# Graph network: where the sum of the edge attributes is taken in the sort stage

### Which function is being tuned?

```python
# x: 3125 x 128, 50000 edges, edge_attr: 50000 x 32
loop = jnp.arange(n)
src = jnp.concatenate([edge_index[0], loop])
dst = jnp.concatenate([edge_index[1], loop])
ea = jnp.concatenate([edge_attr, jnp.broadcast_to(edge_attr.mean(0), (n, 32))], 0)
x_l, x_r = (x @ W_l).reshape(n, H, C), (x @ W_r).reshape(n, H, C)
e = (ea @ W_e).reshape(-1, H, C)
m = leaky_relu(x_l[src] + x_r[dst] + e, 0.2)
alpha = jnp.einsum('ehc,hc->eh', m, att)
# softmax of alpha over the edges of one dst, weighted sum of x_l[src],
# then a feed-forward block, and three further graph layers
```

### What was edited?

The loop on PE gets one float32 matmul for each group: the matrix of ones times the attributes of the group's four tiles (128 columns), added into a PSUM tile of its own over all 104 groups. After the loop DVE reduces this tile, 128 x 128, to 128 x 32 and scales it; the reduction over 128 x 13312 and the matmul behind it are gone. PE waits for the loaded attributes ahead of its loop.

```diff
--- before.py
+++ after.py
@@ -514,12 +514,12 @@
         asum = s.sb("asum", [P, DE])
         place = s.sb("place", [P, 2, G], I32)
         rec = s.sb("rec", [P, 2, G, RW])
-        loaded, summed, meaned = s.sem("loaded"), s.sem("summed"), s.sem("meaned")
+        loaded, summed, added = s.sem("loaded"), s.sem("summed"), s.sem("added")
         recs = s.sem("recs")
         sent = [s.sem(f"sent{p}") for p in range(2)]
         order = Order(s, k, dict(lo=k["lo"][:, 0, :], hi=k["hi"][:, 0, :], mid=k["mid"], midh=k["midh"]), k["base"][:, 0, :])
         hist = Histogram(s, k, {x: k[x][:, 1, :] for x in ("lo", "hi")}, G, k["wpart"])
-        mean = hist.out[:, 2 * NT:2 * NT + DE]
+        total = s.ps("total", [P, G * DE])
         block = s.block()
         n = T // (2 * G)
 
@@ -549,10 +549,10 @@
             order.onehot(v, 0, 0)
             each_ahead(v, n, body)
             hist.bases(v, k["base"][:, 1, :], k["deg_src"][:, :], k["weight_src"][:, :])
-            v.wait_ge(loaded, 16)
-            v.tensor_reduce(asum[:, :], attr[:, :, :].rearrange("p t w -> p w t"), AX.X, ALU.add).then_inc(summed, 1)
-            v.wait_ge(meaned, 1)
-            v.tensor_scalar(k["mean"][:, :], mean, 1.0 / E, None, ALU.mult).then_inc(summed, 1)
+            v.wait_ge(summed, 1)
+            v.tensor_reduce(asum[:, :], total[:, :].rearrange("p (t w) -> p w t", w=DE), AX.X, ALU.add).then_inc(added, 1)
+            v.wait_ge(added, 1)
+            v.tensor_scalar(k["mean"][:, :], asum[:, :], 1.0 / E, None, ALU.mult)
 
         @block.tensor
         def _(pe):
@@ -563,14 +563,17 @@
                         order.prepare(pe, *nxt)
                     if not isinstance(g, int) or g > 0:
                         hist.add(pe, g - 1, 1 - p)
+                    pe.matmul(total[:, :], k["ones"][:, :], attr[:, bass.ds(g * G, G), :].rearrange("p t w -> p (t w)"),
+                              start=False, stop=False, skip_group_check=True)
 
             hist.open(pe)
+            pe.matmul(total[:, :], k["zerob"][:, :], k["zerob"][:, 0:G * DE], start=True, stop=False)
             order.prepare(pe, 0, 0)
+            pe.wait_ge(loaded, 16)
             each_ahead(pe, n, body)
+            pe.matmul(total[:, :], k["zerob"][:, :], k["zerob"][:, 0:G * DE], start=False, stop=True).then_inc(summed, 1)
             hist.add(pe, 2 * n - 1, 1)
             hist.close(pe)
-            pe.wait_ge(summed, 1)
-            pe.matmul(mean, k["ones"][:, :], asum[:, :], start=True, stop=True).then_inc(meaned, 1)
 
         @block.scalar
         def _(act):
```

### Where does the old version spend its time?

The page is one execution under the profiler, slowest core; times in us unless marked ns, Lnnn a source line. Parts: engine busy times, 40 slices in busy tenths (PEclk is TensorE's granted clock), DMA queues, the critical chain, the costliest instruction groups (busy, mean ns, idle before and its releaser), DMA issues. The chain is left out here.

```text
span 3873.9 us, 65733 instructions
## 1 busy us (share of the span) xinstructions
PE 2395.1 (62%) x17241; PEld 1854.6 (48%) x17242; DVE 2512.5 (65%) x7680; ACT 1158.1 (30%) x3456; POOL 1614.7 (42%) x1673
## 2 busy tenths in 40 slices
PE   1333332477777643935986566547777778659498
PEld 1333332355655433833436555536666666535345
DVE  8677777666666668744778777757787775521302
ACT  0666664111111103731006555532222220110100
POOL 0677775277777400000007777726677760000000
PEclk9999999688888766967996666666666668779698
DMA  2100000366665302604761111114445438334142
GB/s 82 43 15 15 14 15 12 83 160 155 154 157 155 99 0 86 196 0 168 303 265 54 52 52 52 52 33 146 147 149 165 147 122 216 86 136 180 74 170 102
DMA packets 421237, 417.44 MB, mean 108 GB/s; under 512 B 99568, under 2 KB 387312, under 8 KB 409488
## 3 DMA queue, kind: packets, MB, share of 16 engines
q1 hardware_dynamic: 311072, 267.76, 21.6%
q0 software_dynamic: 53248, 89.99, 8.3%
q10 hardware_dynamic: 56816, 58.40, 4.3%
HBM read 249.99 MB, written 165.97 MB: 107 GB/s over the span
## 5 line engine op out<-in xcount | busy, mean ns | idle before, releaser
L1790 POOL DMA_INDIRECT rel_rows<-relation,rel_idx x416 | 396.7, 953 | 809.3 <-issue 809.3
L899 POOL DMA_INDIRECT score_rows<-left,score_ends x416 | 413.7, 994 | 262.3 <-issue 120.0
L602 POOL DMA_INDIRECT records<-sort_rec,sort_place x416 | 403.3, 969 | 241.8 <-issue 128.4
L2164 POOL DMA_INDIRECT messages<-spread_msg,spread_to x416 | 398.4, 958 | 245.8 <-DVE spread_msg L2096 133.2
L1247 PE MATMUL conv_acc<-conv_dense,kept_cuts 128*128 128x512 bf16 (+1 forms) x1500 | 314.2, 371 | 39.3 <-DMA conv_dense<-dense 39.3
L1807 PE MATMUL rel_acc<-rel_hot,rel_rows 128*128 128x128 f32 x832 | 177.6, 381 | 195.7 <-issue 118.0
L1189 PE MATMUL spread_counts<-spread_both,spread_lo 128*128 128x100 bf16 x1216 | 252.2, 360 | 51.2 <-DVE spread_both L1174 51.2
L1202 ACT CAST spread_stage<-spread_counts 128x400 bf16<-128x400 f32 x304 | 149.6, 492 | 434.1 <-PE spread_counts L1189 433.3
L480 PE MATMUL sort_got<-sort_base_hi,sort_oht 128*128 128x25 bf16 x416 | 35.8, 182 | 354.8 <-ACT sort_oht L506 354.8
L929 PE MATMUL score_z<-early_web,score_at_sb 128*128 128x512 f32 x208 | 148.1, 801 | 168.6 <-DMA score_rows<-left,score_ends 114.7
L1807 PEld LDWEIGHTS rel_acc<-rel_hot,rel_rows 128*128 128x128 f32 x832 | 153.2, 276 | 203.6 <-issue 138.4
(11 more groups left out here) (439 smaller groups left out, 6292.7 us busy)
## 6 DMA issues: line engine op xcount, KB each, us to landing
relation<-relation_out SPq DMA_DIRECT2D x50, 1280.0 KB
conv_dense<-dense SPq DMA_DIRECT2D x18, 3200.0 KB
dense<-spread_stage ACTq DMA_DIRECT2D x19, 1600.0 KB
avg_rows<-messages SPq DMA_DIRECT2D x52, 516.0 KB
score_win<-right SPq DMA_DIRECT2D x416, 64.0 KB
leftsrc<-score_rows ACTq DMA_DIRECT2D x52, 512.0 KB, 3.3
gat_rows<-leftsrc SPq DMA_DIRECT2D x52, 512.0 KB
spread_win<-table SPq DMA_DIRECT2D x416, 64.0 KB
```

The source lines that it names most:

```text
L602: pool.indirect_dma_start(out=d["records"][:, :], out_offset=bass.IndirectOffsetOnAxis(ap=place[:, p, u:u + 1], axis=0), in_=rec[:, p, u, ...
L899: pool.indirect_dma_start(out=rows[:, h, u, :], out_offset=None, in_=d["left"][:, :], in_offset=bass.IndirectOffsetOnAxis(ap=ends[:, h, u: ...
L1790: pool.indirect_dma_start(out=rows[:, h, u, :], out_offset=None, in_=d["relation"][:, :], in_offset=bass.IndirectOffsetOnAxis(ap=idx[:, h, ...
L2164: pool.indirect_dma_start(out=d["messages"][:, :], out_offset=bass.IndirectOffsetOnAxis(ap=to[:, h, u:u + 1], axis=0), in_=msg[:, h, u, :] ...
```

### What were the times without the change?

| what | us |
|---|---|
| time, median of 3 runs | 3887.72 (3880.48 to 3892.22) |
| the profiled execution, its own time | 3875.75 |
| its span in the trace | 3873.9 |
| DVE busy over the span | 2512.5 (65%) |
| PE busy over the span | 2395.1 (62%) |
| POOL busy over the span | 1614.7 (42%) |
| first and last copy of attributes into a record, start | 106.6 and 639.4 |
| the DVE reduction of the attributes, start and duration | 645.1 and 22.337 |
| the DMA that loads the attributes, issue | 87.1 |

### What was predicted before the run?

The prediction took POOL's scatters to bound the loop and DVE's attribute reduction to set the stage's end. From 3887.7 us it took off 18.8, with nothing added for the matmul, giving 3869 us, range 3860 to 3878.

### What happened to the run time?

Run time stayed within half a per cent, down by 0.34%.

| | median us | lowest to highest | runs |
|---|---|---|---|
| kernel before | 3880.01 | 3874.1 to 3892.22 | 9 |
| changed kernel | 3867.24 | 3863.84 to 3875.45 | 9 |

The ratio is 0.9966 with a 95% interval of 0.9955 to 0.9977, so the change takes off 0.34%, about 13 us (9 to 17 by the interval: 3880 x 0.0023 and x 0.0045). Over more runs the kernel before came out at 3880.01, not at the 3887.72 of its first three. The profiled execution of the changed kernel took 3865.55 us, its span is 3863.7.

The account below looks back on a forecast made before the run.

Parts of the forecast that it names:

- the reduction is alone on the path at the stage's end: Sort stage's end: DVE's attribute reduction starts at 645.07 us, when everything else is nearly done, and lasts 22.34 us.
- DVE would then be ready at once: Stage's end: a 128 x 128 reduction and scaling remain, an estimated 0.5 us, so DVE is ready at about 645.7.
- the scatters' landing would hold the stage's end: POOL's last scatter starts at 645.68 and lands 3.86 us later; with 0.95 us of barrier, next stage at about 650.5.
- 18.8 us of saving: Stage's end: the next stage was to start at about 650.5 us in place of 669.28.
- A larger barrier when POOL comes last: Stage's end: a likelier leak than the rival, together with code loading put at 1 to 5 us.
- code loading: Stage's end: possible leak, loading that the long reduction hid; with the larger barrier put at 1 to 5 us.
- POOL's row of scatters bounds the loop: Loop: 79 scatters stand in 100 us, 1.27 us each, about 5.1 us per group of four; PE is busy for 37.
- the loop's matmul costs nothing: PE's loop: two records of about 381 ns, some 0.8 us a group, fit into PE's 3.4 us wait for ACT.
- PE's wait for the attributes ahead of its loop costs nothing: Ahead of the loop: it adds no time, as ACT's wait for the attributes holds up PE already.
- The rival: PE's loop: matmul doesn't fit the gap, adding 83 us, ending at about 3952; chance of over 0.3% slower 0.04.
- The level: Whole kernel: forecast time of 3869 us, 0.48% faster; chance of over 0.3% faster 0.85.

### Why was the prediction right in direction and too large in size?

The main cause of the measured 0.34%: the DVE reduction over 128 x 13312 elements, 22.34 us long, stood alone at the end of the sort stage and held all engines at the barrier. Adding the attributes up on PE inside the loop takes it away, but only 13.7 us of it were to be had. Behind it lies POOL's own tail: about 2.3 us until its last scatter has landed, then a drain of 6.603 us, then 0.9 us of barrier. From the last scatter's start to the next stage it took 23.60 us before and 9.92 after, and the latter within 0.01 us in all six traces without the long reduction. 13.7 of 3880 us is 0.35%, a ratio of 0.9965; measured were 0.9966 (0.9955 to 0.9977) and, when the changed kernel was timed again in a later session, 0.9960 (0.9948 to 0.9973).

Point by point:

- **That the reduction is alone on the path at the stage's end** was right. With a quarter of it put back on DVE (5.70 us) nothing moved: the next stage still began 9.92 us after the last scatter. What fits beside POOL's tail is free; the whole of it, 22.34 us, stuck out, and the next stage began 23.60 us after.
- **That DVE would then be ready at once** was right: the reduction of the 128 x 128 tile takes 0.28 us and DVE ends with the last scatter's issue. (By the prediction's own terms, 645.07 + 0.5, it would be ready at 645.6, not 645.7; nothing hangs on it.)
- **That the scatters' landing would hold the stage's end, and the next stage start 4.8 us after the last scatter (3.86 us to land and the same 0.95 us for the barrier)** is the step that failed. It was mis-sized: 9.92 us. What the sum left out is POOL's drain of 6.603 us between its last wait and the barrier. It stands in the trace of before too, from 648.1 to 654.7 us, under the reduction; the barrier was priced from a case in which POOL had long been through it. The landing, in turn, was taken too long: 3.86 us in place of about 2.3. The two errors partly cancel, and 18.8 us of saving became 13.7. "A larger barrier when POOL comes last" was named among the leaks of 1 to 5 us, but not counted in. Of code loading, the other leak named, there is no sign: landing, drain and barrier (2.3 + 6.6 + 0.9) fill the 9.92 us to within 0.1.
- **That POOL's row of scatters bounds the loop** was right: 416 scatters at 1.26 us each are about 525 us of the 536 from the first one's start to the last one's.
- **That the loop's matmul costs nothing, as PE waits 3.4 us in each group for ACT** stands, within what single traces can tell, though the first pair of them spoke against it (last scatter 7.7 us later). With the matmul made twice the last scatter came at 643.5 us and with none at 645.4, in one session; in another, on another chip, it came at 666.5 us with the matmul and at 664.5 with none and a quarter of the reduction behind the loop. The difference is about 2 us, once either way, while the same program's last scatter lay at 653.4 and at 666.5 us in two traces. The 7.7 us of the first pair go with the landings of the scatters: DVE's wait for them was 60.0 us before and 71.3 after, and it ran from 58 to 84 us over the eight traces whatever the matmul. The matmul's cost on PE was sized well: its two records are 492 ns long in the mean, not 381, but overlap, and their 80.8 us in 104 groups are the forecast 0.8 us each. PE's wait ahead of the look-ups fell from 354.8 us to 302.9 with it and to 249.7 with two, so the matmul does fill idle time.
- **That PE's wait for the attributes ahead of its loop costs nothing** was right: the first scatter started at 109.4 us before and at 109.2 after.
- **The rival, 0.8 us on top of each of 104 groups**, would have made 3952 us. No trace shows any of it.
- **The level**: 3869 was forecast from 3887.7, and 3867.24 was measured beside 3880.01. That the two times are so close is in part luck: the kernel before came out 7.7 us faster over nine runs than over its first three, which outweighed the 6 us of saving that were missing. The saving itself, 18.8 forecast and 12.8 between the medians, is the better test. The forecast of over 0.3% faster came true narrowly, at 0.34% with an interval of 0.23 to 0.45%.

The Trainium skill, in "DMA: Bandwidth & Descriptors", section "Anatomy of one DMA — SWDGE (gpsimd) path", puts a fixed cost of about 2.0 us on each such DMA, most of it the confirmation that the data has landed. The traces roughly agree at the stage's end: POOL is through its wait 2.3 us after the last scatter's issue begins (653.4 to 655.7). In the trace of the kernel before DVE waited for the landing of 61 groups, and from the start of a group's last scatter to DVE's going on it was 2.36 us in the median, but 3.4 to 5.7 us in 17 of them. The 3.86 us of the prediction is one of those 17, and so the wrong one to price an ordinary landing with.

### What carries over to other kernels?

When a long operation is taken off a stage's end, look under it for the next engine's tail down to the barrier, the queue's own instructions too (drains, waits), and not only for that engine's last row of work. A reduction of data that already lies in SBUF is cheap on an engine that idles inside a loop held by another; ask first how much of it would be free at the stage's end as it is (here a quarter was). And one pair of traces doesn't price a loop whose length moves by more than the effect from trace to trace: compare kernels with and without the suspect in one session on one chip. When one landing is taken from a trace as a price, read the others first: here they had two sizes.

### What did the runs show of the hardware?

- POOL's drain at the end of this stage, behind 416 indirect DMAs and the waits for their landing, took 6.603 us in all eight traces, whether or not another engine was still at work. At the end of a later stage, behind 416 indirect DMAs of messages and the same kind of waits, it took 2.678 us in all eight. So the number of DMAs alone doesn't set it. What it waits for is open: no run changed it.
- Landings of the scatters have two sizes. Counting the groups from 0, DVE goes on late, 3.3 to 8.2 us after the start of the last scatter two groups earlier, at the same 17 groups in all eight traces (5, 12, 18, 25, 31, 38, 44, 51, 57, 64, 70, 77, 83, 90, 96, 102, 103), so about every sixth or seventh, and now and then at a neighbour of one of them. Why is open.
- The loop's length goes with how late the late ones are. Every wait of POOL for places that is longer than 0.5 us inside the loop is at one of these groups or the next, in all eight traces. The latest landing is 5.1 to 5.8 us in the five traces with the last scatter at 643.5 to 646.4, 6.6 with it at 653.4, and 7.6 and 8.2 with it at 664.5 and 666.5. Why this differs, by chip, session or execution, stays open.
